# Zero matmuls ahead of the first transposes, and the weight splits at the start dealt out anew

### What is the reference?

```python
x = x + _layernorm(attn(_layernorm(x), w_q, w_k, w_v, w_o))       # 4 x 512 tokens, H = 256, 16 heads, causal
x = x + _layernorm(ffn(_layernorm(x), ...))

# in ffn, on all 2048 tokens
x = w_norm * (xf * rsqrt(mean(xf * xf) + EPS))
probs = softmax(x @ w_router)                                       # 32 experts, top 4, capacity 128
y = silu(buf @ w_gate) * (buf @ w_up) @ w_down                      # F = 176, for each expert
sh = silu(x @ sw_gate) * (x @ sw_up) @ sw_down                      # shared expert, FS = 704
out = scattered(y) + sigmoid(x @ w_shared_gate) * sh
return inp + out
```

### What does the change do?

TensorE multiplies 14 times zeros by zeros before its first transpose and 5 times after the transposes, before the first `qkv` job, so POOL clears `zero_b` first. VectorE makes the low part of `wqkv`, after its norms and before it drains the transposes. The raw weights of the shared expert land in `probs[0]` instead of `probs[1]`, and their split is cut in two: the first half follows the drains of the jobs 0 and 1 (ScalarE) and their splits (VectorE), the second half comes between the drains of jobs 2 and 3 on ScalarE and after `keys(1)` on VectorE. The waits for its end move to the exponentials on ScalarE, and on TensorE behind the transposes of the attention output. The casts of the constants on VectorE move behind the drains of the transposes.

```diff
-        swgu_raw = probs[1][:, S * 2:S * 2 + KH * 2 * FS].rearrange("p (k f) -> p k f", k=KH)
+        swgu_raw = probs[0][:, 0:KH * 2 * FS].rearrange("p (k f) -> p k f", k=KH)
...
-            sp.wait_ge(pool_init, 7)
+            sp.wait_ge(pool_init, 8)
...
+            nc.gpsimd.memset(zero_b[:, :], 0.0).then_inc(pool_init, 1)
             nc.gpsimd.memset(qs[:, :, :, :].bitcast(f32), 0.0).then_inc(pool_init, 1)
...
-            nc.gpsimd.memset(zero_b[:, :], 0.0).then_inc(pool_init, 1)
             nothing = pool.to_reg(0.0)
-            pool.wait_ge(wqkv_loaded, 16)
-            for k in range(KH):
-                pool.wait_ge(wqkv_high, k + 1)
-                nc.gpsimd.tensor_tensor(wqkv_sb[1][:, k, :], wqkv_raw[:, k, :], wqkv_sb[0][:, k, :], ALU.subtract).then_inc(wqkv_ready, 1)
...
+            def idle_zeros(z, n):
+                for _ in range(n):
+                    mm(z[:, S:2 * S], zero_b[:, :], zero_b[:, None, :].to_broadcast([P, S // P, P]), start=True, stop=True)
+
+            pe.wait_ge(pool_init, 1)
+            idle_zeros(ps[3], 14)
             pe.wait_ge(const_loaded, 16)
...
                 if not shared:
-                    pe.wait_ge(const_ready, 5)
+                    pe.wait_ge(const_ready, 4)
...
                     pe.wait_ge(late_loaded, 48)
+                    pe.wait_ge(const_ready, 5)
...
             for i in range(2):
                 transposed(ph, 0, i)
+            idle_zeros(ps[3], 5)
             pe.wait_ge(wqkv_ready, 2)
...
+            def shared_high(k):
+                go(swgu_sb[0][:, k, :], swgu_raw[:, k, :], ACT.Copy).then_inc(swgu_high, 1)
+
             def batch(ph, b, shared, ahead):
                 if shared:
                     gate(ph, b, 0)
                 for t in (2, 3):
                     qkv(ph, b, t)
+                    if not shared and t == 2:
+                        shared_high(1)
...
                     act_e.wait_ge(empty_written, 16)
+                    act_e.wait_ge(const_ready, 5)
...
-            act_e.wait_ge(split_loaded, 32)
-            for k in range(KH):
-                go(swgu_sb[0][:, k, :], swgu_raw[:, k, :], ACT.Copy).then_inc(swgu_high, 1)
-            act_e.wait_ge(const_ready, 5)
             for t in range(2):
                 qkv(Phase("start"), 0, t)
+            act_e.wait_ge(split_loaded, 32)
+            shared_high(0)
             batch(Phase("first"), 0, False, True)
...
+            def shared_low(k):
+                dve.wait_ge(swgu_high, k + 1)
+                return v.tensor_tensor(swgu_sb[1][:, k, :], swgu_raw[:, k, :], swgu_sb[0][:, k, :], ALU.subtract)
...
                     keys(1)
+                    shared_low(1).then_inc(const_ready, 1)
                     keys(2)
...
             first_norm(0)
+            for k in range(KH):
+                dve.wait_ge(wqkv_high, k + 1)
+                v.tensor_tensor(wqkv_sb[1][:, k, :], wqkv_raw[:, k, :], wqkv_sb[0][:, k, :], ALU.subtract).then_inc(wqkv_ready, 1)
+            for i in range(2):
+                transposed_low(Phase("start"), 0, i)
             dve.wait_ge(const_loaded, 16)
             v.tensor_copy(ident_r[:, :], ident).then_inc(const_ready, 1)
...
-            for i in range(2):
-                transposed_low(Phase("start"), 0, i)
-
+
+            dve.wait_ge(pool_init, 10)
+            for t in range(2):
+                split(Phase("start"), t, link)
             dve.wait_ge(split_loaded, 32)
             link(v.tensor_copy(wr_sb[0][:, :, :], wr_raw))
             v.tensor_tensor(wr_sb[1][:, :, :], wr_raw, wr_sb[0][:, :, :], ALU.subtract)
-            for k in range(KH):
-                dve.wait_ge(swgu_high, k + 1)
-                last = v.tensor_tensor(swgu_sb[1][:, k, :], swgu_raw[:, k, :], swgu_sb[0][:, k, :], ALU.subtract)
-            last.then_inc(const_ready, 1)
-            dve.wait_ge(pool_init, 10)
-            dve.wait_ge(const_ready, 5)
-            for t in range(2):
-                split(Phase("start"), t, link)
+            shared_low(0)
```

More of the change, by code:

```diff
@@ L466, in _ @@
             nc.gpsimd.memset(V[:, :, :], 0.0).then_inc(pool_init, 1)
-            pool.wait_ge(pool_init, 3)
+            pool.wait_ge(pool_init, 4)
             nc.gpsimd.memset(ks[:, :, :, MROW:MROW + 4].bitcast(f32), 1.0).then_inc(pool_init, 1)
@@ L1032, in _ @@
             act_e.wait_ge(const_loaded, 16)
-            act_e.wait_ge(pool_init, 5)
+            act_e.wait_ge(pool_init, 6)
             for i in range(2):
                 transposed(Phase("start"), i)
-            act_e.wait_ge(split_loaded, 32)
-            for k in range(KH):
-                go(swgu_sb[0][:, k, :], swgu_raw[:, k, :], ACT.Copy).then_inc(swgu_high, 1)
-            act_e.wait_ge(const_ready, 5)
             for t in range(2):
                 qkv(Phase("start"), 0, t)
+            act_e.wait_ge(split_loaded, 32)
+            shared_high(0)
             batch(Phase("first"), 0, False, True)
```

### What did one profiled run look like?

The page is one execution under the profiler, slowest core; times in us unless marked ns, Lnnn a source line. Parts: engine busy times, 40 slices in busy tenths (PEclk is TensorE's granted clock), DMA queues, the critical chain, the costliest instruction groups (busy, mean ns, idle before and its releaser), DMA issues.

```text
span 561.0 us, 9124 instructions
## 1 busy us (share of the span) xinstructions
PE 510.5 (91%) x3048; PEld 372.8 (66%) x3048; DVE 351.9 (63%) x1066; ACT 265.0 (47%) x493; POOL 190.8 (34%) x279
## 2 busy tenths in 40 slices
PE   1999989899998989999898999999899899999983
PEld 0866647596666878766587876668668566677531
DVE  6587745758679674985877488666661344454237
ACT  2645763265774234587532447762232344444114
POOL 7112330110432731033273103337127155564602
PEclk9999999999999998999999999999999999999997
DMA  8990000000000210000021051059240399878594
GB/s 299 360 376 24 2 0 1 2 0 1 1 2 11 100 70 0 0 0 0 0 71 67 1 203 56 1 159 280 75 115 19 112 295 301 179 114 227 62 298 151
DMA packets 42980, 56.57 MB, mean 101 GB/s; under 512 B 4391, under 2 KB 33997, under 8 KB 42816
## 3 DMA queue, kind: packets, MB, share of 16 engines
q1 hardware_dynamic: 35264, 47.59, 26.6%
q0 software_dynamic: 7680, 8.53, 8.2%
HBM read 34.34 MB, written 26.35 MB: 108 GB/s over the span
## 4 chain that ended last, share of the span: by engine, by line
PE 42%; DVE 12%; DMA 10%; issue 9%; POOL 6%; ACT 2%; DVEq 0%; POOLq 0%; ACTq 0%; SPq 0%
PE ps L569 8%; POOL slots_dram L484 6%; PE ps L613 5%; PE ps L639 5%; PE ps L834 4%; DMA acc_dram<-V,tok 4%; PE ps L664 3%; PE ps L653 3%; DMA OT<-slots_dram 3%; PE ps L848 2%; DMA acc_dram<-act_sb,tok 2%; PE ps L591 2%; PE ps L692 2%; PE ps L615 2%; PE ps L798 2%
## 5 line engine op out<-in xcount | busy, mean ns | idle before, releaser
L1270 DVE TENSOR_REDUCE mx<-ps 128x4 f32<-128x1024 f32 (+2 forms) x96 | 95.6, 1040 | 23.5 <-PE ps L615 23.1
L506 POOL TENSOR_SCALAR_AFFINE_SELECT probs<-probs 128x256 f32<-128x256 f32 x128 | 50.6, 407 | 144.0 <-ACT probs L970 129.8
L484 POOL DMA_INDIRECT slots_dram<-xn,slot x64 | 63.1, 986 | 37.4 <-issue 18.9
L970 ACT ACTIVATE probs<-ps 128x896 f32<-128x896 f32 x64 | 57.5, 917 | 13.6 <-PE ps L639 11.4
L613 PE MATMUL ps<-KTe,QT 128*128 128x256 f32 (+3 forms) x128 | 46.3, 369 | 0.6 <-ACT KTo L949 0.6
L613 PE MATMUL ps<-KTo,QT 128*128 128x256 f32 (+3 forms) x128 | 45.7, 364 | 0.0
L615 PE MATMUL ps<-tri_b,ident_b 128*128 128x128 bf16 (+2 forms) x176 | 44.7, 254 | 0.0
L834 PE MATMUL ps<-weights,act_sb 128*128 128x352 f32 x128 | 43.2, 460 | 0.2 <-ACT act_sb L1060 0.2
L653 PE MATMUL ps<-probs,V 128*32 128x128 f32 (+3 forms) x512 | 38.6, 436 | 1.3 <-POOL probs L506 1.3
L495 POOL CAST qs<-qs 128x256 fp32r<-128x256 f32 x16 | 6.8, 424 | 95.9 <-DVE ks L1235 95.9
L569 PE MATMUL ps<-xnT_high,swgu_high 128*128 128x512 f32 x88 | 37.9, 431 | 0.2
(11 more groups left out here) (185 smaller groups left out, 1163.4 us busy)
## 6 DMA issues: line engine op xcount, KB each, us to landing
weights<-in_wgu SPq DMA_DIRECT2D x32, 352.0 KB, 5.6
slots_dram<-probs SPq DMA_DIRECT2D x1, 4352.0 KB, 21.4
acc_dram<-act_sb SPq DMA_DIRECT2D x2, 2176.0 KB, 21.9
OT<-slots_dram SPq DMA_DIRECT2D x32, 136.0 KB, 3.4
weights<-acc_dram SPq DMA_DIRECT2D x8, 512.0 KB, 8.1
weights<-in_wd SPq DMA_DIRECT2D x20, 192.0 KB, 5.9
probs<-in_wd SPq DMA_DIRECT2D x12, 192.0 KB, 4.9
acc_dram<-probs SPq DMA_DIRECT2D x4, 512.0 KB, 3.1
```

The costliest lines, as they stand in the source:

```text
L484: nc.gpsimd.indirect_dma_start(slots_dram, bass.IndirectOffsetOnAxis(ap=slot[:, t, k:k + 1].bitcast(u32), axis=0), xn[:, t, :], None, boun ...
L506: last = nc.gpsimd.affine_select(out=v, in_=v, compare_op=ALU.is_ge, fill=nothing, base=0, pattern=[[0, 2], [1, P]], channel_multiplier=-1)
L970: o = go(pA[c % 2][:, heads[0], :], z[:, 0:896], ACT.Exp)
L1270: v.tensor_reduce(mx[:, t, 4 * c + heads[0]:4 * c + heads[0] + n], z, AX, ALU.max).then_inc(drained[ph.slot("max", c, i)], 1)
```

### How long did it take before?

| | us |
|---|---|
| median of 3 runs | 566.14 |
| lowest, highest | 562.64, 566.19 |
| profiled execution, its own time | 562.71 |
| its span | 561.0 |
| PE busy | 510.5 (91%) |
| DVE busy | 351.9 (63%) |
| ACT busy | 265.0 (47%) |
| POOL busy | 190.8 (34%) |
| chain that ended last, share of PE | 42% |

### What was predicted before the run?

The bound at the start was VectorE's norms, weight split and drain, then TensorE's four jobs. Gains of 1.8 and 2.2 us made 4.0, about 2.8 net after give-backs: 562.6 us, between 558.8 and 566.2.

### What happened to the run time?

Faster: a run takes 0.53% less time than it did.

Over 20 runs each the kernel took 563.55 us (median) against 566.13: a ratio of 0.9947, interval 0.9922 to 0.9972, which is 3.0 us, give or take 1.4. It is a little faster, and by less than 1%.

A forecast was written before the change was run, and what follows sets the result against it.

The forecast's parts named there:

- the earlier start: Chain before the first query-key-value job: without POOL's work that job starts near 12.5 instead of 14.36 us, 1.8 us gained.
- the conflict: Start of the chain: VectorE's four norms (4.36 us) and POOL's two subtractions (3.76 us) slow each other.
- at speed from the start: TensorE's query-key-value jobs: with the zeros ahead, the engine runs at full speed from the start, another 2.2 us gained.
- the way to the other side: Clock falls between zeros and jobs, while shared expert's copies delay the first batch beyond POOL's saving: 567.5 us; slower 0.03.
- What is given back: Moved work: high parts (2.63 us) into ScalarE's drains, low parts (3.16 us) into VectorE's; costs named: 0.8 and 0.7 us.
- ScalarE's second copy: Among ScalarE's drains: the second high-part copy delays the drain of job 3 by about 0.8 us.
- VectorE's second subtraction: Key stage: this 1.58 us subtraction meets some 0.9 us of idle time, so it gives back 0.7 us.
- its sum of 4.0 gained and 2.8 net: Whole change: 4.0 us gained at the end of the four jobs, about 2.8 us net after what is given back.
- The time of 562.6: Whole kernel: predicted time 562.6 us, between 558.8 and 566.2; within 1% at 0.75.

### Why was the prediction right, and where its steps were off?

The forecast was 562.6 us, most likely within 1% of the time before; measured were 563.55 us and a ratio of 0.9947 (0.9922 to 0.9972), 3.0 us faster.

**The main cause** is that POOL no longer works beside VectorE's norms: this starts the projections 1.63 us earlier, and it lets the zeros pay, which without it gained nothing. Four norms took 4.36 us beside POOL's two subtractions and 1.38 us without them, and the first projection started at 12.73 us instead of 14.36. In terms of VectorE, on which this stretch hangs: 2.98 us less for the norms, 0.54 us of casts that no longer stand ahead of the drain of the transposes, and 1.8 us more for the two subtractions of 768 columns that it took over, which makes 1.7 us; the norms themselves began 0.15 us later (8.91 instead of 8.76). With POOL's subtraction put back alone, the norms took 4.46 us, the projection started at 15.68, the end of batch 0's attention came 4.30 us later than in the changed kernel, and the whole kernel was no faster than before (ratio 1.0034, 0.9997 to 1.0072). Of the 4.30 us, 2.95 stand at the start of the projections, and 1.33 are slow matmuls. Not all of it is POOL's own cost: the clock fell between the slow transposes, and the second group of zeros, which then took 2.34 us instead of 1.24, held the first projection back by some 1.6 us (an estimate from the end of VectorE's drain at 13.96). With POOL's part moved but both groups of zeros left out, 1.57 of the 3.39 us of lead at the end of batch 0's attention remained; this is what the earlier start is worth alone.

The prediction had read the conflict from the stretched norms and put the earlier start at 1.8 us; it was 1.63. In the changed kernel too, one POOL cast took 1.79 us beside a VectorE subtraction of 1.82, where it takes 0.40 alone. And the norms were not evenly stretched: before the change two of the four took about 0.4 us, as all four do after it, and two about 1.9, as long as one of POOL's subtractions (1.85 and 1.95). The Trainium skill, page "SBUF — State Buffer", section "Terms", says that VectorE and GpSimd share one pair of ports, which one instruction holds to its end while the other engine is blocked. These rows agree.

**The zeros** are the second cause, of about the same size where the clock holds, and the step that was put too simply. The prediction said that with zeros ahead TensorE would be at speed from the start, worth 2.2 us. In the first profile it was: the first four 512-column matmuls took 1.17 us instead of 2.05, and the lead grew from 1.63 us at the start of the projections to 3.68 at their end, so the speed gave 2.05 against the kernel before. With the zeros taken out they took 2.04 us again, the projections ended 1.84 us later, and the lead at the end of batch 0's attention shrank from 3.39 to 1.57 us; the whole kernel then stood at 0.9989 (0.9953 to 1.0026), an interval that still overlaps that of the full change, so the zeros' share is shown in the traces and not in the whole time.

But this does not come with the program. The zeros end near 6.5 to 7 us, and the first transpose comes at 9.5 to 9.8. In a second profile of the same kernel the granted clock fell to 0.50, the lower level of 1.2 GHz, behind 2.76 us of idle time, and the eight transposes took 1.94 us instead of 1.32. Of the five profiles with 14 zeros ahead, over four kernels, only that first one kept the clock up to the projections. The zeros added alone to the old kernel gained nothing (1.0003, 0.9967 to 1.0039): slow norms let the transposes trickle, the clock fell, and with the second group of zeros at that clock the first projection came 1.2 us later than without zeros. So the first half of what was named as the way to the other side, that the clock falls between zeros and projections, did come true in some executions; the second half, that the shared expert's copies cost more than the POOL work saves, did not. What the fall costs differs: in that second profile the clock was back by about 13 us, the first four matmuls took 1.28 us, and only some 0.3 us were lost at the end of batch 0's attention (97.59 against 96.96, with norms that began 0.35 later); with the split moved back the first four took 2.04 us. With 26 zeros, which closed the stretch ahead of the transposes, the clock read 1.00 from 8 to 14 us. The Trainium skill, page "TensorE: Matmul & The Clock Gate", section "What's actually happening", says that the lower clock is the default, that activity releases it, and that the point of change varies from run to run. The two profiles of one program agree: the same 14 zeros took 4.82 us in one and 5.36 in the other, and the clock held in one and fell in the other.

**What is given back** was overestimated. The prediction named 0.8 us, by which ScalarE's second copy (of the second half of the shared expert's weights) would delay the drain of the last projection, and 0.7 for VectorE's second subtraction, of the same half, among the keys. That is 1.5, but its sum of 4.0 gained and 2.8 net takes only 1.2 off; by its own terms the net would have been 2.5. The copy ended at 21.55 us, just as the drain was due: the drain began 0.2 us behind its matmuls as before, so nothing was lost. The subtraction of 1.61 us used up the two idle stretches that stood there before (0.21 and 0.93 us), and of the lead of 3.68 us 3.39 were left at the end of the batch: 0.29 given back.

**Where the halves of the sum went.** The forecast net of 2.8 us and the measured 3.0, give or take 1.4, agree partly by luck, because the misses pull opposite ways: less given back than thought, but a speed gain that only some executions have in full. The time of 562.6 is itself not 2.8 us below the median before (566.14, which gives 563.3); which time it was taken from isn't said. The split of the shared weights, moved back alone, left the ratio at 0.9959 (0.9926 to 0.9992), which can't be told from the whole change; whether it is needed when the projections run fast was only argued.

**Off the path of the change**, the profiled spans (561.0 before, 561.5 after) hid the gain. A lead of 3.05 us still stood at 294 us; a dip of the granted clock, to a mean of 0.83 between 300 and 320 us in that one execution, took it all by the next milestone (386.94 and 387.00 us). What stays open is how often the clock holds over the idle stretch: it held in one of two profiles of the changed kernel.

### What carries over to other kernels?

Before POOL is used to relieve VectorE, look at what VectorE does at that moment: a group of short operations whose mean is several times that of the same shape elsewhere (here 1.09 us against 0.35, by the four norms' 4.36 and 1.38) is a sign that the two wait for each other, and moving the work onto the busier engine can be the faster way. Warming matmuls are safest when they reach up to the real work, and that work then runs without gaps: look at the idle time behind them, and mind that those placed late run at the low clock if it fell, and then delay the work that they should speed up. Where two profiles differ by a few microseconds in half a millisecond, compare them at common milestones, and leave the verdict on the whole to many runs.

### What did the runs show of the hardware?

- In the kernel before, the clock column reads 1.00 while four 512-column matmuls took 2.05 us, against 1.09 later; with the zeros added to it, four as slow (1.96 us) come with 0.50. The window of the kernel before:

```profile
14.00:16.00 2.00, 1.67 (x5) 1.38 (x5) 1.32 (x5) 1.93 (x3) 0.00 (x0) 1.00 1.10 358
```

  Ahead of the first change of level, the durations tell the speed and the column doesn't, so the mean clocks of kernels with and without zeros can't be compared.
- Whether TensorE keeps its clock over just under 3 us without a matmul differed between two executions of one program: it held over 2.95 us and fell over 2.76.
- The load of `wqkv` was ready for ScalarE between 7.89 and 9.88 us in the eight profiles (7.89 before, 9.29 after), with the same issue time of 2.31 us; in the latest of them VectorE had to wait for it, which moved the first projection by 0.55 us.
- Beside POOL's subtractions of 1.85 and 1.95 us, two of VectorE's norms of 128x256 took about 0.4 us and two about 1.9; without them all four took 0.41.
